# Linear causal attention with a routed expert layer: smaller first scatters, earlier sums of past values, a choice of experts in two halves

## What was changed

The first scatters carry 16 rows instead of 128, and there are ten instead of sixteen: one for the first six slots, two for the last two. All waits on f_sc[r] count accordingly.

The sums of past values are formed from the raw weights, wvraw, in one product for each half of the heads; wvraw gets memory that nothing else takes before the expert layer. For the first batch the scan moves into the second pair, sums(0) into the third pair ahead of the norms, and the constants and values_parts(0) to the end of DVE's third pair, ahead of batch_scale(1) (the constants, L1004 to L1018, as they were). The bank moves in psum_order with it.

choose is cut in two: choose_first (best and second best logit, and their difference) stays at the end of the second tile, choose_second (the second expert's mask, counts and running positions) goes to the end of the third, and rank_at moves rank, exponential and place_rows from the third tile to the fourth. The last batch keeps its places. The gate of the scatters moves a tile back, from 3 + c to 4 + c.

In the eighth tile of a batch the first maximum goes behind the four copies. At the start ACT's weight copies are spread between the root, the tiles and the copies of x.

```diff
@@ placement: the raw weights of the values get memory of their own
         xTh, xTl = place("xTh", [P, NCP, 2, P], f32r), place("xTl", [P, NCP, 2, P], f32r)
-        at[0] += 4 * 4 * NCP * P - 512
+        wvraw = place("wvraw", [P, H * DH])
+        at[0] += 4 * 3 * NCP * P - 2560
...
         at[0] = num_at
-        wvraw = place("wvraw", [P, H * DH])
...
+        def landed(r):
+
+            return 1 if r < RT - 2 else 2
...
         def rank_at(b):
-            return 2 if b < B - 1 else 1
+            return 3 if b < B - 1 else 1
@@ psum_order
                 if j < 2:
                     yield from uses_x(j + 2)
+                if j == 2:
+                    yield ("VC", 0)
                 if j > 0:
                     yield from uses_norm(j - 1, 1)
...
-            yield ("VC", 0)
             yield from uses_V(0)
@@ gpsimd
-            for n in range(2):
-                for r in range(RT):
+            for r in range(RT):
+                for n in range(landed(r)):
                     if n > 0:
                         pool.wait_ge(f_sc[r], 16)
-                    pool.indirect_dma_start(ys_d, bass.IndirectOffsetOnAxis(ap=dump[:, r:r + 1], axis=0),
-                                            blank[:, 0, 0:D], None).then_inc(f_sc[r], 16)
+                    pool.indirect_dma_start(ys_d, bass.IndirectOffsetOnAxis(ap=dump[0:16, r:r + 1], axis=0),
+                                            blank[0:16, 0, 0:D], None).then_inc(f_sc[r], 16)
             for r in range(RT):
-                pool.wait_ge(f_sc[r], 32)
+                pool.wait_ge(f_sc[r], 16 * landed(r))
...
-                    pool.wait_ge(a_N, 2 * (b * CB + (3 + c if b < B - 1 else 2 + c // 2)) + 1)
+                    pool.wait_ge(a_N, 2 * (b * CB + (4 + c if b < B - 1 else 2 + c // 2)) + 1)
...
-                    pool.wait_ge(f_sc[r], 16 * (i4 + 2))
+                    pool.wait_ge(f_sc[r], 16 * (i4 + landed(r)))
@@ scalar
-            act.wait_ge(w_in[0], 16)
-            for n in range(2):
+            def weights_hi(n):
+                act.wait_ge(w_in[n // 2], 16)
                 act.activation(Wh[:, 512 * n:512 * n + 512], wraw[:, 512 * n:512 * n + 512], ACT.Copy).then_inc(s_wh, 1)
+
+            weights_hi(0)
             batch_root(0)
+            weights_hi(1)
             for g in range(4):
                 normalise(g)
-            act.wait_ge(w_in[1], 16)
-            for n in range(2, 4):
-                act.activation(Wh[:, 512 * n:512 * n + 512], wraw[:, 512 * n:512 * n + 512], ACT.Copy).then_inc(s_wh, 1)
+            x_hi(0)
+            weights_hi(2)
+            x_hi(1)
+            weights_hi(3)
             act.wait_ge(w_in[2], 16)
             act.activation(rwh[:], rwf[:], ACT.Copy).then_inc(s_wh, 1)
-            x_hi(0)
-            x_hi(1)
...
-                    result(i - 2, (r - 2) % RT, s, i4 + 2 if r >= 2 else i4 + 1)
+                    result(i - 2, (r - 2) % RT, s, i4 + 1)
@@ vector
-            def choose(b):
+            def choose_first(b):
...
-                dve.tensor_tensor(mm[:], m2[:], m1[:], ALU.subtract).then_inc(s_mm, 1)
+                link(dve.tensor_tensor(mm[:], m2[:], m1[:], ALU.subtract))
+                dve.sem_inc(s_mm, 1)
+
+            def choose_second():
                 first_of(m2, L2[:], 1)
...
                 if j < 2:
                     x_lo(j + 2)
+                if j == 1:
+                    dve.wait_ge(s_late, 9)
+                    values_before(0)
                 if j > 0:
                     norm_max(j - 1, 1)
...
                 norm_max(j, 0)
                 if j == 2:
...
+                    values_parts(0)
                     batch_scale(1)
...
-            values_before(0)
-            values_parts(0)
             norm_max(3, 1)
...
                 if c == CB - 1 and more:
-                    norm_max(G, 0)
                     for f in range(4, 8):
                         copy_fill(G, f)
+                    norm_max(G, 0)
                     norm_max(G, 1)
...
                 if c == 0 and not more:
-                    choose(b)
+                    choose_first(b)
+                    choose_second()
...
                     if c == 1:
-                        choose(b)
+                        choose_first(b)
+                    if c == 2:
+                        choose_second()
@@ tensor
             def sums(b):
                 wait_bank(pe, "VC", b)
+                if b == 0:
+                    pe.wait_ge(w_in[3], 16)
                 pe.wait_ge(e_xsr, b + 1)
-                for n, w in enumerate((Wvh, Wvl)):
-                    for par in range(2):
-                        last = pe.matmul(pbank("VC", b)[halves(par), :], xsr[:].rearrange("p a s -> p (a s)"),
-                                         w[:, 512 * par:512 * par + 512].bitcast(f32), start=(n == 0), stop=(n == 1),
-                                         tile_position=(0, DH * par))
+                for par in range(2):
+                    last = pe.matmul(pbank("VC", b)[halves(par), :], xsr[:].rearrange("p a s -> p (a s)"),
+                                     wvraw[:, 512 * par:512 * par + 512], start=True, stop=True, tile_position=(0, DH * par))
                 last.then_inc(a_vc, 1)
...
                 if j < 2:
                     transpose_x(j + 2)
+                if j == 2:
+                    sums(0)
                 if j > 0:
                     norms(j - 1, 1)
...
-            sums(0)
             values(0)
```

More of the change, by code:

```diff
@@ L532, in _ @@
             for r in range(RT):
-                pool.wait_ge(f_sc[r], 16 * (TILES // RT + 2))
+                pool.wait_ge(f_sc[r], 16 * (TILES // RT + landed(r)))
             barrier(pool, 1)
@@ L862, in state @@
                             dve.wait_ge(z_tail, 16)
-                            for t_ in f_sc:
-                                dve.wait_ge(t_, 32)
+                            for r in range(RT):
+                                dve.wait_ge(f_sc[r], 16 * landed(r))
                             dve.tensor_copy(new, d).then_inc(e_st, 1)
@@ L1002, in _ @@
                 if j == 2:
[L1003 to L1020 removed]
+                    dve.wait_ge(s_late, 9)
+                    dve.wait_ge(s_const, 15)
+                    for n in range(2):
+                        links[0] += 1
+                        dve.tensor_copy(causal[halves(n), :], tri[halves(n), halves(n)]).then_inc(s_chain, 1)
+                    links[0] += 1
+                    dve.tensor_scalar(cntf[DH:P, 0:1], cntf[DH:P, 0:1], -float(DH * DH), None, ALU.add).then_inc(s_chain, 1)
+                    links[0] += 1
+                    dve.tensor_scalar(cntf[:, 1:2], negf[:, 0:1], 1.0, None, ALU.add).then_inc(s_chain, 1)
+                    dve.wait_ge(s_chain, links[0])
+                    link(dve.tensor_tensor(cntf[:, 0:1], cntf[:, 0:1], cntf[:, 1:2], ALU.mult))
+                    for n in range(2):
+                        links[0] += 1
+                        dve.tensor_copy(VC[:, n, :, DH], cntf[:, 0:1].broadcast_to([P, HP])).then_inc(s_chain, 1)
+                    dve.wait_ge(s_chain, links[0])
+                    values_parts(0)
+                    batch_scale(1)
             norm_max(3, 1)
```

15 lines of the change are left out of this document (removed).

## The computation

```python
xn = _layernorm(x)
q, k, v = heads(Wq), heads(Wk), heads(Wv)          # 16 heads of 64, from xn
qn = max over the tokens of norm(q)                 # the same for k
q, k = q / qn, k / kn
kv = cumsum(k[..., :, None] * v[..., None, :])      # over the tokens
num = cumsum(v) + einsum(q, kv)
den = arange(1, n + 1) + einsum(q, cumsum(k))
attn = (num / den) @ Wo.T + bo
probs = softmax(xn @ router_w); top 2 of 8 experts, weights scaled to sum 1
ffn = sum over the two of weight * (silu(xn @ gate) * (xn @ up)) @ down
out = x + attn + ffn
```

## Where the time went without the edit

| | |
|---|---|
| median of 3 runs | 1373.83 us (1367.58 to 1375.96) |
| profiled execution: its time, its span | 1375.33 us, 1373.6 us |
| PE busy (matmul) | 1242.6 us, 90% of the span |
| PE busy (weight load) | 1087.7 us, 79% |
| DVE, ACT, POOL busy | 932.9, 708.5, 368.6 us |
| mean granted clock of PE | 0.963 of 2.4 GHz |

### Its profile

One profiled execution on the slowest core, in us unless ns is written; L12 is line 12 of the kernel. 1 busy time (PEld: TensorE's weight loads), 2 busy tenths in 40 slices (PEclk: granted clock), 3 DMA queues, 4 the chain that ended last, 5 costly groups with the idle time before them and its releaser, 6 DMA issues.

```text
span 1373.6 us, 59302 instructions
## 1 busy us (share of the span) xinstructions
PE 1242.6 (90%) x23920; PEld 1087.7 (79%) x23921; DVE 932.9 (68%) x2662; ACT 708.5 (52%) x1683; POOL 368.6 (27%) x605
## 2 busy tenths in 40 slices
PE   6689999998999999999999999999689999999960
PEld 5468878887887788888788888878579999999960
DVE  6567768776876777787687778667365555555532
ACT  4355656646665654666566466555244444444430
POOL 5300112121111111112111211213523555555546
PEclk9799999999999999999999999999789999999995
DMA  6000000000000000000000000020121222222218
GB/s 212 26 3 6 11 11 17 9 13 13 12 13 10 16 9 13 13 11 13 11 15 10 15 11 11 15 95 18 35 62 52 62 62 61 61 61 62 61 59 348
DMA packets 36324, 55.56 MB, mean 40 GB/s; under 512 B 7600, under 2 KB 26544, under 8 KB 35856
## 3 DMA queue, kind: packets, MB, share of 16 engines
q1 hardware_dynamic: 25744, 29.02, 7.0%
q0 software_dynamic: 9216, 19.17, 4.1%
q10 hardware_dynamic: 1152, 4.19, 0.7%
HBM read 28.33 MB, written 24.02 MB: 38 GB/s over the span
## 4 chain that ended last, share of the span: by engine, by line
PE 70%; DVE 17%; issue 6%; POOL 2%; DMA 2%; ACT 1%; another core or an unknown queue 1%; POOLq 0%; SPq 0%; DVEq 0%; ACTq 0%
PE bank L1142 9%; PE bank L1143 8%; PE bank L1144 8%; PE bank L1312 7%; PE bank L1418 6%; PE bank L1240 6%; PE bank L1292 5%; PE bank L1277 4%; PE bank L1266 3%; PE bank L1179 3%; PE bank L1226 3%; PE bank L1411 3%; PE bank L1302 3%; DVE qs L778 2%; DVE num L849 2%
## 5 line engine op out<-in xcount | busy, mean ns | idle before, releaser
L473 POOL COPY xn<-meta 128x2 f32<-128x2 f32 x128 | 24.9, 195 | 748.6 <-PE bank L1277 747.3
L530 POOL DMA_INDIRECT expert_rows<-yt,wdi x136 | 132.0, 971 | 142.7 <-ACT yt L700 104.3
L575 ACT ACTIVATE kn<-bank 128x512 f32<-128x512 f32 x128 | 69.5, 595 | 192.9 <-PE bank L1226 171.4
L1142 PE MATMUL bank<-xTh,Wh 128*128 128x256 f32 x512 | 154.6, 302 | 2.2 <-DVE xs L772 1.5
L1144 PE MATMUL bank<-xTl,Wh 128*128 128x256 f32 x512 | 147.6, 288 | 5.5 <-issue 5.5
L1143 PE MATMUL bank<-xTh,Wl 128*128 128x256 f32 x512 | 147.4, 288 | 2.1 <-issue 1.8
L593 ACT ACTIVATE qs<-qs,cvec 128x128 f32<-128x128 f32 x480 | 146.1, 395 | 0.7 <-DVE cvec L824 0.2
L1142 PEld LDWEIGHTS bank<-xTh,Wh 128*128 128x128 f32 x512 | 100.4, 196 | 53.0 <-issue 45.6
L1312 PEld LDWEIGHTS bank<-WoT,numT 128*128 128x128 f32 x1024 | 123.1, 193 | 16.1 <-issue 11.7
L477 POOL DMA_INDIRECT sorted_tokens<-xn,slot x128 | 123.4, 964 | 40.5 <-POOL xn L473 29.1
L1312 PE MATMUL bank<-WoT,numT 128*128 128x128 f32 x1024 | 128.8, 279 | 0.8 <-ACT numT L586 0.8
(11 more groups left out here) (214 smaller groups left out, 3024.7 us busy)
## 6 DMA issues: line engine op xcount, KB each, us to landing
xt<-sorted_tokens SPq DMA_DIRECT2D x137, 66.0 KB
er<-expert_rows SPq DMA_DIRECT2D x16, 512.0 KB, 8.3
xa<-in_x SPq DMA_DIRECT2D x8, 512.0 KB, 11.6
out<-ot ACTq DMA_DIRECT2D x8, 512.0 KB, 6.6
gu<-in_gate_up_w SPq DMA_DIRECT2D x1, 2816.0 KB, 11.1
expert_rows<-yt,wdi POOLq DMA_INDIRECT x136
sorted_tokens<-xn,slot POOLq DMA_INDIRECT x128
wraw<-in_wkq SPq DMA_DIRECT2D x2, 512.0 KB, 5.7
```

The lines of the kernel that those rows point to most:

```text
L530: pool.indirect_dma_start(ys_d, bass.IndirectOffsetOnAxis(ap=wdi[:, r:r + 1], axis=0), yt[:, r, :], None).then_inc(f_sc[r], 16)
L1142: pe.matmul(dst, ah, bh, start=start, stop=False)
```

## A guess before measuring

TensorE was taken to bound the kernel (70% of the chain, VectorE 17%). From the profiled 1375.3 us, terms summed to -26.6 gave 1348.7, less 1.5 to the runs' median 1347.2, stated as 1348; range 1338 to 1362.

## On the chip

The edit saved 1.6% of the run time.

The changed kernel takes 1350.85 us (median of 4 runs, 1348.9 to 1352.54), the kernel before beside it 1373.93 (4 runs, 1367.58 to 1375.96): a ratio of 0.9842, 95% interval 0.9811 to 0.9872. That is 1.6% faster; the prediction said 1348, range 1338 to 1362. The profiled execution has a span of 1350.7 us against 1373.6.

The account below looks back on a forecast made before the run.

Parts of the forecast that it names:

- First scatters: Beginning, third pair's squares: ten scatters of 16 rows remove the whole stall, -13.3 us (bounds 0 and 13.3).
- Rival (a): First scatters: stall goes by scatters, not rows; ends at 43.0, 5.5 us lost, time 1353.5 us; chance 0.16.
- comparison with the expert tiles: Expert tiles: full scatters at a lower rate, one in 2.2 us, do no harm; used for taking the full 13.3.
- ACT's order: Start: spread weight copies let the first x copy and first fill come earlier, -1.5 us (bounds 0.5 and 1.6).
- Sums in the third pair: Beginning, third and fourth pair: 5.4 us gained, 4.8 paid, 1.6 for low clock; net +1.0 (bounds -0.6, +4).
- Unsplit weights: Seventh tile of seven batches: four matmul passes instead of eight, 0.96 us each, -6.7 us (bounds 5 and 6.7).
- Choice in halves: Second tile of seven batches: heads start sooner with the second half a tile later, -5.4 us (bounds 3 and 7).
- Maxima behind copies: Eighth tile of seven batches: copies start at once, 0.61 us each, -4.3 us (bounds 3.5 and 4.3).
- Later gates: Last batch: the scatter burst grows from fifteen to eighteen, +3.5 us (bounds -1 and +17).
- (b): Beginning: the first scatters' stall stays as it is, its cause elsewhere; 1361 us, chance 0.09.
- (d): Batch loop: slower than before, as later scatter landings hold up ACT's reuse of rows; 1388 us, chance 0.03.
- (c): Last batch: burst swells by twelve more scatters instead of three, about 13 us more, 1361 us; chance 0.08.

Follow-up runs that it names:

- sixteen_16: Changed kernel with sixteen first scatters of 16 rows instead of ten, in the order of the kernel before: 1360.54 us.
- ten_128: Changed kernel with its ten first scatters taking 128 rows each again instead of 16: 1348.17 us.
- sums_late: Changed kernel with the first batch's sums, constants and split of values put back behind the four pairs, weights still unsplit: 1348.13 us.
- choose_whole: Changed kernel with the choice of experts whole again in the second tile, ACT's exponential and POOL's gates one tile earlier: 1356.99 us.
- paced: Changed kernel with the same ten first scatters of 16 rows, each held back until VectorE copied two more fills: 1345.27 us.
- slow_last: Changed kernel with a 1 us memset ahead of each last-batch scatter, padding two at a time, the batch before released earlier: 1351.35 us.
- best_late: Changed kernel with first scatters held back for VectorE's fill copies, first batch's sums behind the four pairs, expert weights in four pieces: 1342.82 us.
- gu_pieces: Changed kernel with the expert weights loaded in four pieces, each behind the heads of one of the last batch's first four tiles: 1347.04 us.

## Afterwards

### Why the prediction was right in its total, and where its steps failed

- **First scatters (-13.3).** The step that failed. I took the whole stall as gone, because the rows fall to an eighth; the rows count only through the pace. The squares came 9.4 us earlier (52.24 to 42.83), 1.2 of it by the start, so the term was -8.2; sixteen_16, with first heads 8.4 us later than the changed kernel, gives the same for the six scatters and their order. Rival (a), the stall goes by scatters, forecast an end at 43.0 and 5.5 us lost; measured were 42.83 and 5.78. Its number was right by luck, its reason only half: ten at the old spacing of 1.28 us, from which I worked it out, lose nothing (ten_128). My comparison with the expert tiles held the right reason, their low rate, but I gave the credit to the rows.
- **ACT's order (-1.5).** The first x copy runs at 10.61 instead of 11.84: -1.2. Only 0.6 of it is left at the copies of the second pair's queries (34.55 before, 33.91 after): the scan that DVE takes ahead of them was not free, though I had counted on DVE leading there.
- **Sums in the third pair (+1.0).** Right against the kernel before, part by part: from the third pair's squares of keys to the fourth pair's squares of queries 20.8 us pass (42.83 to 63.60) instead of 14.5, so 6.3 were paid (4.8 and 1.6 forecast); from there to the last maximum 3.5 (67.06) instead of 8.6, so 5.2 were gained (5.4 forecast). That is +1.1, and the beginning adds up: -1.2 - 8.2 + 1.1, and 0.1 behind the maximum, are its -8.2. What I left out is that unsplit weights make the sums cheaper in their old place too: in sums_late the two stretches take 13.7 and 6.6 us. Against that kernel the move costs 4.2 us, so the change would have been better without it.
- **Unsplit weights (-6.7).** The seven intervals behind the seventh tiles' heads got 0.87 us shorter each: -6.1.
- **Choice in halves (-5.4).** Undone, it costs 6.1 us in the time and 6.0 in the loop. That is less simple than my one gap: against choose_whole the seven intervals behind the third tiles are 15.8 us shorter, those behind the fourth 5.3 and behind the fifth 3.7 longer. The matmuls of the ranks moved from the third tiles to the fourth as well, and which part is the choice itself no run separates.
- **Maxima behind copies (-4.3).** The norms wait 5.1 us less in all, but the intervals themselves got only 0.3 to 0.6 us shorter where no pause falls into them, 2 to 4 us in seven batches.
- **Later gates (+3.5).** Failed: choose_whole with the earlier gates has the same 92.3 us. What stands in a row in the 60th tile is fifteen in both; the later gates only put three more into the tile behind. Why the last batch got 4.3 us shorter than before is not shown; it can be chance, as paced, sixteen_16, sums_late and ten_128, with the changed kernel's code there, take 92.3 to 95.4.
- **Not in the sum:** 3.1 us more of PE's pause beside the expert weights, 4.50 instead of 1.42. The pauses of 0.8 to 1.5 us behind packets of code also wander through the loop: with the same code in it, its first 56 tiles took from 798.4 to 802.7 us in the twelve kernels that change nothing there, the changed kernel being the longest. Differences of 2 to 4 us between the times of single kernels above can be no more than that.

Short by 5.6 at the beginning and by 6.0 from there to the 57th tile (3.1 of it the pause), over by 7.8 in the last batch: the total came right partly by luck. (The terms of the sum add up to -26.7, not -26.6.) Rivals (b) and (d) are out; of (c), the 61st tile's heads did pass inside the burst, at 961.0, but released four scatters more, not twelve, and the last batch got no longer.

### What to carry to other kernels

Count GpSimd's scatters by the row in which they stand, not by bytes: here four or five were nearly free, and in longer rows at full rate each further one stopped PE, ACT and DVE for about as long as it takes or longer. Pace them with other work of GpSimd or with waits on progress, but only as far as the last one still lands before its reader. Keep a big load away from stretches in which PE runs through much code, or split it. An edit that moves DVE work under PE pays only if the banks it holds are not the next ones that PE fills; and weigh such a move against the kernel with the rest of the change, not against the kernel before.

### What the runs showed of the hardware

- A dense row of scatters slows the issue of PE's own instructions, not only the waits between engines. In the kernel before, one group of like matmuls is cut into pieces that start 0.7 us apart or twice that; PE's timeline there:

```profile
968.05 0.38 PE L1240 MATMUL bank<-qs,ks 64*64 64x64 f32 x2 [0.47 <-issue]
968.75 0.26 PE L1240 MATMUL bank<-qs,ks 64*64 64x64 f32 x1 [0.32 <-issue]
969.46 0.47 PE L1240 MATMUL bank<-qs,ks 64*64 64x64 f32 x3 [0.45 <-issue]
970.18 0.26 PE L1240 MATMUL bank<-qs,ks 64*64 64x64 f32 x1 [0.25 <-issue]
970.90 0.46 PE L1240 MATMUL bank<-qs,ks 64*64 64x64 f32 x3 [0.46 <-issue]
972.32 0.47 PE L1240 MATMUL bank<-qs,ks 64*64 64x64 f32 x4 [0.95 <-issue]
```

- Why is open. It is not the bytes (ten_128) nor the DMA engines' load (0.10 in slow_last, without a stall, as in the stalled stretches with 0.10 to 0.15). Late code is not it either: in the kernel before no packet of code came between 962.43 and 983.76, and PE still issued its matmuls one by one, 81 from 960 to 980. Whether the recording of the trace itself has a part in it no run here can tell, since each was recorded.
- One load of 2816 KB held PE's issue for 3.38 to 4.50 us in the changed kernel and seven others, and for 1.42 in the kernel before; while four pieces were loaded no such pause was over 1.51 us (best_late; 1.08 in gu_pieces).
- From 100 to 880 us every pause of PE of 0.75 us and more that names no engine ended 1.2 to 1.5 us after a 16 KB packet of code had landed (changed kernel and kernel before).
